# A four-layer transformer chain: weight chunks in a ring of four, own tiles for the second attention, one of its turns moved to VectorE, new engine orders

### What is the reference?

```python
x = L0_attn_x                                       # (16, 512, 256) f32
x = x + L0_attn(layernorm(x), ...)   # A: q,k,v projections; phi = silu + 1; per head (phi_k^T v), then phi_q @ kv; @ Wo.T + bo
x = x + L0_ffn(layernorm(x), ...)    # B: h = silu(x W1^T s1) * (x W2^T s2); h = gelu(h H1^T s); h = gelu(h H2^T s); h W3^T s3
                                     #    W1, W2: 1024x256, H1, H2: 1024x1024, W3: 256x1024, all ternary
x = x + L1_attn(layernorm(x), ...)   # C: softmax(q k^T / 16) v over 512 tokens, one head, @ w_out
x = x + tanh(layernorm(x) @ weight @ aux_weight1 @ aux_weight2 + bias)   # D
```

### Which lines change?

`hw` holds four chunks instead of eight. A slot that is freed by chunk j of a layer gets chunk j + 4 of the order h1 0..7, h2 0..7. In the first tile the other four chunks lie in a tile over the space that x's fourth slot and the second attention's new tiles take later. x has four slots. The second attention has its own `xn`, `turned` and `kv_b`. The first turn in C becomes T (VectorE, ScalarE copy, GpSimd subtraction), the second stays LT. The wait on `out_ready` moves from AKV to CQ. All five engines have new orders in the body; in END the order of TensorE is the old one.

```diff
-SLOTS = 3
+SLOTS = 4
+HELD = 4
@@ BODY plan: the first c:LT becomes c:T, placed after G2; c:CB before it @@
-        hw = sb("hw", [P, KH, KH, P], F32R)
+        hw = sb("hw", [P, HELD, KH, P], F32R)
...
+        x_at = -(-nc.sbuf_base // 32) * 32
         x = sb("x", [P, SLOTS, NB, D])
+        c_xn = sb("c_xn", [P, NB, D])
+        c_turned = sb("c_turned", [P, KD, S])
+        c_kv_b = sb("c_kv_b", [P, NB, D])
+        h_first = nc.alloc_sbuf_tensor_at("h_first", [P, KH - HELD, KH, P], F32R, offset=x_at + 4 * (SLOTS - 1) * NB * D)
+        def chunk_of(c, j):
+            return h_first[:, j - HELD] if in_first(c) and j >= HELD else hw[:, j % HELD]
+        def in_first(c):
+            return c.it is None and c.now.get("h_uses", 0) < KH
...
+        second = early._replace(xn=c_xn, turned=c_turned, kv_b=c_kv_b)
...
+            def land_chunk(name, j, first=False):
+                tile = h_first[:, j - HELD] if first and j >= HELD else hw[:, j % HELD]
+                sp.dma_start(tile.rearrange("p k n -> p (k n)").bitcast(F32), a["scratch_" + name][j])\
+                  .then_inc(h_loaded[j if first else j % HELD], 16)
...
-                    land_chunk("h2T" if kind == "G" else "h1T", j)
+                    if in_first(c):
+                        land_chunk("h2T", j, True)
+                    elif (kind == "G") == (j < HELD):
+                        land_chunk("h1T", (j + HELD) % KH)
+                    else:
+                        land_chunk("h2T", (j + HELD) % KH)
...
+            walk_first(part, SP_ORDERS)
+            sp.wait_ge(all_checked, 1)
+            sp.dma_start(x[:, SLOTS - 1], x_in[SLOTS - 1]).then_inc(x_loaded[SLOTS - 1], 16)
+            walk_rest(part, SP_ORDERS)
...
                 elif kind == "CQ":
                     dve.wait_ge(s[own.own + "xn_ready"], c.value(own.own + "xn_ready"))
+                    wait(dve, s[own.own + "out_ready"], c.value(own.own + "out_ready"))
...
                 elif kind == "AKV":
-                    if j == 0:
-                        wait(dve, s[own.own + "out_ready"], c.value(own.own + "out_ready"))
...
 PE_ORDERS "BODY"
-         H5 H6 H7 W0 W1 U0 a:AKV0 U1 a:AKV1 U2 a:AKV2 U3 a:AKV3 U4 U5 a:AS a:AQ U6 a:AM U7 G0a a:AO G0b c:LT G1a
-    c:CV     G1b c:CZ G2 c:CS0 G3a c:CS1 c:CP0 c:CS2 G3b c:CO0 c:CP1 c:CS3 G4a c:CO1 c:CP2 G4b c:CO2 c:CP3 G5a
-    c:CO3 G5b G6     c:LT G7 c:CFa H0a c:CFb H0b H1 H2 H3 H4
+         H5 H6 H7 W0 W1 U0 U1 a:AKV0 a:AKV1 a:AKV2 U2a U2b a:AKV3 U3a U3b U4a U4b U5 a:AS a:AQ a:AM U6 U7 G0a
+    a:AO G0b G1a c:CV c:CZ G1b G2a c:CS0 G2b c:CS1 G3a c:CP0 c:CS2 G3b c:CO0 c:CP1 c:CS3 G4a c:CO1 c:CP2 G4b
+    c:CO2 c:CP3 G5a c:CO3 G5b G6 G7 H0a H0b c:LT H1a H1b H2 c:CFa c:CFb H3 H4
 DVE_ORDERS "BODY"
-         a:AST H5 a:ANO a:Ta H6 H7 a:Tb W0 W1 c:CSTa U0 a:AKV0 U1 a:AKV1 c:CSTb U2 a:AKV2 U3 a:AKV3 U4 U5 a:AS
-    a:AQ U6 a:AM U7 c:CNO a:AO n:BST0 c:LT c:CQ G0 n:BST1 c:CV G1 c:CZ c:CS0 G2 c:CS1 c:CP0 c:CS2 c:CO0 c:CP1
-    c:CS3     c:CO1 c:CP2 G3 G4 c:CO2 c:CP3 n:BNO0 c:CO3 c:DSTa c:DSTb G5 c:DNO n:NT0a G6 c:LT n:NT0b G7 n:NTL0
-    n:BNO1     c:CF H0 n:NT1a H1 n:NT1b H2 n:NTL1 H3 H4
+         a:AST a:ANO H5 H6 a:Ta H7 a:Tb W0 W1 c:CSTa U0 c:CSTb a:AKV0 U1 a:AKV1 U2 a:AKV2 a:AKV3 U3 c:CNO U4
+    c:Ta a:AS U5 a:AQ U6 a:AM U7 c:Tb a:AO c:CQ n:BST0 n:BST1 c:CV G0 c:CZ n:BNO0 n:NT0a c:CS0 G1 c:CS1 n:NT0b
+    c:CP0 c:CS2 c:CO0 n:NTL0 c:CP1 c:CS3 G2 c:CO1 c:CP2 c:CO2 c:CP3 c:CO3 c:DSTa c:DSTb G3 n:BNO1 c:DNO G4 G5
+    n:NT1a G6 G7 c:LT H0 n:NT1b H1 c:CF H2 H3 n:NTL1 H4
 ACT_ORDERS "BODY"
-         H5 H6 H7 a:T U0 a:AKV0 U1 a:AKV1 U2 a:AKV2 U3 a:AKV3 U4 U5 a:AQ U6 a:AM U7 c:LT G0 G1 c:CV c:CZ G2
-    c:CS0 c:CP0 c:CS1 c:CS2 c:CP1 c:CS3 G3 c:CP2 G4 c:CP3 G5 G6 c:LT n:NT0 G7 c:CF H0 H1 H2 n:NT1 H3 H4
+         H5 H6 H7 a:T U0 a:AKV0 U1 a:AKV1 U2 a:AKV2 a:AKV3 U3 U4 U5 a:AQ U6 a:AM U7 c:T G0 c:CV c:CZ G1 c:CS0 G2
+    c:CP0 c:CS1 c:CS2 n:NT0 c:CP1 G3 c:CS3 c:CP2 c:CP3 G4 G5 G6 G7 H0 c:LT n:NT1 H1 c:CF H2 H3 H4
 POOL_ORDERS "BODY"
-         a:AST a:AB a:T U0 U1 c:CST U2 U3 U4 U5 U6 U7 c:CB n:BST0 n:BST1 c:DST c:CF
+         a:AST a:T U0 U1 c:CST U2 a:AB U3 U4 c:CB U5 U6 U7 c:T n:BST0 n:BST1 c:DST c:CF
 SP_ORDERS "BODY"
-         H5 H6 H7 G0 G1 G2 G3 G4 G5 G6 G7 H0 c:CF H1 H2 H3 H4
+         H5 H6 H7 G0 G1 G2 G3 G4 G5 G6 G7 H0 H1 H2 c:CF H3 H4
```

More of the change, by code:

```diff
@@ L149 @@
 PLAN = steps_from("""
[L150 to L153, removed]
+    H5 a:AST a:ANO H6 H7 W0 a:T W1 U0 c:CST U1 a:AKV0 a:AKV1 a:AKV2 U2 a:AKV3 U3 c:CNO U4 U5 a:AS a:AQ U6 a:AB
+    a:AM U7 G0 G1 G2 c:CB c:T a:AO c:CQ n:BST0 n:BST1 c:CV c:CZ n:BNO0 n:NT0 c:CS0 c:CS1 G3 c:CP0 c:CS2 c:CO0
+    n:NTL0 c:CP1 c:CS3 c:CO1 G4 c:CP2 c:CO2 c:CP3 c:CO3 c:DST n:BNO1 G5 c:DNO G6 n:NT1 G7 H0 c:LT H1 H2 c:CF H3
+    n:NTL1 H4""")
 def only(*whose):
@@ L173 @@
 LOOKS = [2 * KD * HID // LOOK, KH * HID // LOOK, *(KH * HID // LOOK // 4 for _ in range(4)), KH * D // LOOK]
-Own = namedtuple("Own", "ring own xn xt qz kv_b values prob_t cq sm")
+Own = namedtuple("Own", "ring own xn turned xt qz kv_b values prob_t cq sm")
 class Counts:
@@ L234 @@
     o:H5 o:H6 o:H7 o:W0 o:W1 U0 U1 U2 U3 U4 U5 U6 U7 G0 G1 G2 G3 G4 G5 G6 G7 H0 H1 H2 c:CST H3 c:CNO H4 H5 c:LT
-    H6 H7 c:CB W0 W1 d:CST c:CQ c:CV c:CZ d:CNO d:LT c:CS0 c:CS1 d:CB d:CQ d:CV c:CP0 c:CO0 d:CZ c:CP1 c:CO1
-    c:CS2 c:CS3 d:CS0 d:CS1 c:CP2 c:CO2 c:CP3 c:CO3 d:CP0 d:CO0 c:DST d:CS2 d:CP1 d:ES0 d:CO1 d:EN0 c:DNO d:CS3
-    d:ET0 c:LT d:ES1 d:EN1 d:CP2 d:EF0 c:CF d:CO2 d:ET1 d:EF1 d:ES2 d:CP3 d:EN2 d:CO3 d:ES3 d:ET2 d:EF2 d:EN3
+    H6 H7 W0 W1 d:CST d:CNO d:LT d:CB d:CQ c:CB c:CQ c:CV c:CZ c:CS0 c:CS1 c:CP0 d:CV d:CZ c:CO0 c:CP1 d:CS0
+    c:CO1 c:CS2 c:CS3 d:CS1 c:CP2 d:CP0 c:CO2 c:CP3 d:CO0 d:CS2 d:ES0 c:CO3 d:CP1 c:DST d:EN0 d:CO1 d:CS3 d:ET0
+    d:ES1 d:CP2 d:EN1 c:DNO d:EF0 d:CO2 d:ET1 c:LT d:CP3 d:EF1 d:ES2 c:CF d:EN2 d:CO3 d:ES3 d:ET2 d:EN3 d:EF2
     d:ET3 d:EF3""")
@@ L249 @@
     m:BT0 a:AKV3 m:BT1 CHECK0 U0 U1 U2 a:AS a:AQ U3 U4 U5 CHECK1 a:AM U6 U7 G0a a:AO G0b G1 G2 G3a FOLD0 G3b G4
-    G5a     CHECK2 G5b G6 CHECK3 G7 H0 H1a CHECK4 H1b H2 H3a CHECK5 CHECK6 H3b H4"""),
+    G5a CHECK2 G5b G6 CHECK3 G7 H0 H1a CHECK4 H1b H2 H3a CHECK5 CHECK6 H3b H4"""),
     "BODY": order_from("""
-         H5 H6 H7 W0 W1 U0 a:AKV0 U1 a:AKV1 U2 a:AKV2 U3 a:AKV3 U4 U5 a:AS a:AQ U6 a:AM U7 G0a a:AO G0b c:LT G1a
-    c:CV     G1b c:CZ G2 c:CS0 G3a c:CS1 c:CP0 c:CS2 G3b c:CO0 c:CP1 c:CS3 G4a c:CO1 c:CP2 G4b c:CO2 c:CP3 G5a
-    c:CO3 G5b G6     c:LT G7 c:CFa H0a c:CFb H0b H1 H2 H3 H4"""),
+         H5 H6 H7 W0 W1 U0 U1 a:AKV0 a:AKV1 a:AKV2 U2a U2b a:AKV3 U3a U3b U4a U4b U5 a:AS a:AQ a:AM U6 U7 G0a
+    a:AO G0b G1a c:CV c:CZ G1b G2a c:CS0 G2b c:CS1 G3a c:CP0 c:CS2 G3b c:CO0 c:CP1 c:CS3 G4a c:CO1 c:CP2 G4b
+    c:CO2 c:CP3 G5a c:CO3 G5b G6 G7 H0a H0b c:LT H1a H1b H2 c:CFa c:CFb H3 H4"""),
     "END": order_from("""
          o:H5 o:H6 o:H7 o:W0 o:W1 U0 U1 U2 U3 U4 U5 U6 U7 G0 G1 G2 G3 G4 G5 G6 G7 H0 H1 H2 H3 H4 H5 H6a c:LT H6b
-    H7     W0 W1 c:CV c:CZ     d:LT c:CS0 d:CVa c:CS1 d:CVb c:CP0 d:CZ c:CO0 c:CP1 d:CS0 c:CO1 c:CS2 c:CS3 d:CS1
-    c:CP2 d:CP0 c:CO2     c:CP3 d:CO0 d:CS2 c:CO3 d:CP1 d:CO1 d:CS3 d:ET0 d:CP2 d:EF0 d:CO2 d:ET1 c:LT d:CP3
-    d:EF1 c:CF d:CO3     d:ET2 d:EF2 d:ET3 d:EF3"""),
+    H7 W0 W1 c:CV c:CZ d:LT c:CS0 d:CVa c:CS1 d:CVb c:CP0 d:CZ c:CO0 c:CP1 d:CS0 c:CO1 c:CS2 c:CS3 d:CS1 c:CP2
+    d:CP0 c:CO2 c:CP3 d:CO0 d:CS2 c:CO3 d:CP1 d:CO1 d:CS3 d:ET0 d:CP2 d:EF0 d:CO2 d:ET1 c:LT d:CP3 d:EF1 c:CF
+    d:CO3 d:ET2 d:EF2 d:ET3 d:EF3"""),
 }
@@ L262 @@
     "FIRST": order_from("""
[L263 to L267, removed]
+         p:AST p:ANO PREP0 p:LT p:AKV0 SCALE p:AKV1 p:AKV2 a:ASTa p:AKV3 a:ASTb PREP1 f:TA0 p:AS p:AQ p:AM a:ANO
@@ L268 @@
+    p:AO a:LT m:BST0 m:BST1 a:AKV0 LOOK00 m:BNO0 a:AKV1 LOOK01 m:BT0 m:BNO1 a:AKV2 CHECK0 a:AKV3 m:BT1 f:TA1
+    f:TA2 U0 LOOK10 U1 U2 LOOK11 a:AS LOOK12 LOOK13 a:AQ U3 U4 U5 CHECK1 a:AM U6 WIDE U7 a:AO n:BST0 n:BST1 G0
+    G1 G2 LOOK20 G3 TAKE0 n:BNO0 G4 CHECK2 LOOK30 n:NT0a G5 n:NT0b G6 CHECK3 LOOK40 G7 n:NTL0 n:BNO1 H0 CHECK4
+    LOOK50 LOOK60 n:NT1a H1 CHECK5 CHECK6 n:NT1b H2 n:NTL1 H3 H4"""),
     "BODY": order_from("""
-         a:AST H5 a:ANO a:Ta H6 H7 a:Tb W0 W1 c:CSTa U0 a:AKV0 U1 a:AKV1 c:CSTb U2 a:AKV2 U3 a:AKV3 U4 U5 a:AS
@@ L270 @@
-    a:AQ U6 a:AM U7 c:CNO a:AO n:BST0 c:LT c:CQ G0 n:BST1 c:CV G1 c:CZ c:CS0 G2 c:CS1 c:CP0 c:CS2 c:CO0 c:CP1
-    c:CS3     c:CO1 c:CP2 G3 G4 c:CO2 c:CP3 n:BNO0 c:CO3 c:DSTa c:DSTb G5 c:DNO n:NT0a G6 c:LT n:NT0b G7 n:NTL0
-    n:BNO1     c:CF H0 n:NT1a H1 n:NT1b H2 n:NTL1 H3 H4"""),
+         a:AST a:ANO H5 H6 a:Ta H7 a:Tb W0 W1 c:CSTa U0 c:CSTb a:AKV0 U1 a:AKV1 U2 a:AKV2 a:AKV3 U3 c:CNO U4
+    c:Ta a:AS U5 a:AQ U6 a:AM U7 c:Tb a:AO c:CQ n:BST0 n:BST1 c:CV G0 c:CZ n:BNO0 n:NT0a c:CS0 G1 c:CS1 n:NT0b
@@ L273 @@
+    c:CP0 c:CS2 c:CO0 n:NTL0 c:CP1 c:CS3 G2 c:CO1 c:CP2 c:CO2 c:CP3 c:CO3 c:DSTa c:DSTb G3 n:BNO1 c:DNO G4 G5
+    n:NT1a G6 G7 c:LT H0 n:NT1b H1 c:CF H2 H3 n:NTL1 H4"""),
     "END": order_from("""
```

(82 more changed lines are left out.)

11 lines of the change are left out of this document (6 added, 5 removed).

### Where does the old version spend its time?

One profiled execution on the slowest core, in us unless ns is written; L12 is line 12 of the kernel. 1 busy time (PEld: TensorE's weight loads), 2 busy tenths in 40 slices (PEclk: granted clock), 3 DMA queues, 4 the chain that ended last, 5 costly groups with the idle time before them and its releaser, 6 DMA issues.

```text
span 1944.8 us, 27379 instructions
## 1 busy us (share of the span) xinstructions
PE 1911.3 (98%) x10170; PEld 1633.5 (84%) x10170; DVE 1345.7 (69%) x3183; ACT 782.1 (40%) x1258; POOL 403.4 (21%) x344
## 2 busy tenths in 40 slices
...
GB/s 371 185 115 33 130 34 82 114 44 131 33 77 107 52 144 22 87 87 55 141 33 110 54 72 124 33 130 35 85 109 44 136 27 84 101 55 130 80 7 23
DMA packets 59241, 171.10 MB, mean 88 GB/s; under 512 B 5296, under 2 KB 25520, under 8 KB 58928
## 3 DMA queue, kind: packets, MB, share of 16 engines
q1 hardware_dynamic: 59104, 169.25, 25.8%
...
## 4 chain that ended last, share of the span: by engine, by line
PE 82%; DVE 7%; ACT 6%; POOL 2%; issue 2%; SPq 0%; DMA 0%; ACTq 0%; DVEq 0%
PE ffn_fill L1152 44%; PE att_fill L1083 23%; PE ffn_fill L1083 11%; DVE turned L801 3%; POOL xt_lo L686 2%; PE att_fill L1170 1%; PE att_fill L1283 1%; DVE sm L908 1%; DVE prob_t_lo L903 1%; ACT whole L1013 1%; ACT L1044 1%; ACT L1013 1%; ACT act_hi L1015 1%; ACT kv_b L1044 1%; ACT prob_t_hi L1048 1%
## 5 line engine op out<-in xcount | busy, mean ns | idle before, releaser
L1152 PE MATMUL ffn_fill<-act_hi,hw 128*128 128x512 f32 x2048 | 804.0, 393 | 0.0
L1152 PE MATMUL ffn_fill<-act_lo,hw 128*128 128x512 f32 x2048 | 798.6, 390 | 0.0
L1152 PEld LDWEIGHTS ffn_fill<-act_lo,hw 128*128 128x128 f32 x2048 | 384.7, 188 | 76.6
L1152 PEld LDWEIGHTS ffn_fill<-act_hi,hw 128*128 128x128 f32 x2048 | 384.7, 188 | 76.5
L1013 ACT ACTIVATE whole<-ffn_fill,scales 128x512 f32<-128x512 f32 x256 | 175.6, 686 | 425.4 <-PE ffn_fill L1152 425.0
L840 DVE TENSOR_TENSOR act_lo<-whole,act_hi 128x512 fp32r<-128x512 f32 x256 | 185.4, 724 | 225.5 <-ACT act_hi L1015 222.5
L681 POOL TENSOR_TENSOR act_lo<-whole,act_hi 128x512 fp32r<-128x512 f32 x128 | 166.6, 1301 | 248.5 <-DVE act_hi L836 247.9
L1083 PE MATMUL ffn_fill<-half_hi,w 128*128 128x512 f32 x512 | 203.5, 398 | 2.7 <-DVE wz_lo L946 2.7
L1083 PE MATMUL ffn_fill<-half_lo,w 128*128 128x512 f32 x512 | 200.7, 392 | 0.0
L1015 ACT ACTIVATE act_hi<-whole 128x512 fp32r<-128x512 f32 x256 | 161.7, 632 | 8.2
L818 DVE STREAM_TRANSPOSE turned_b<-xn_b 32x128 f32<-32x128 f32 x480 | 145.1, 302 | 6.7
...
## 6 DMA issues: line engine op xcount, KB each, us to landing
hw<-scratch_h1T SPq DMA_DIRECT2D x128, 512.0 KB, 3.4
hw<-scratch_h2T SPq DMA_DIRECT2D x128, 512.0 KB, 3.2
...
```

The costliest lines, as they stand in the source:

```text
L1152: last = pe.matmul(bank[:], view(hw[:, j, k, :]), view(moving[:, k, :]), start=k == 0 and half == 0, stop=k == KH - 1 and half == 1)
```

### How long did it take before?

| | |
|---|---|
| time, median of 3 | 1947.64 us (1947.63 to 1947.72) |
| the profiled execution | 1946.51 us, span 1944.8 us |
| TensorE matmul busy | 1911.3 us (98%) |
| VectorE busy | 1345.7 us (69%) |
| ScalarE busy | 782.1 us (40%) |
| GpSimd busy | 403.4 us (21%) |
| DMA | 171.10 MB moved, 25.8% of 16 engines' span on queue 1 |
| one chunk of h1 or h2 (512 KB), issue to landing | 3.4, 3.2 us |
| mean granted TensorE clock | 0.997 |
| chain of waits, share by engine | PE 82%, DVE 7%, ACT 6%, POOL 2%, issue 2% |

### Faster or slower?

Run time went up by 0.53%.

The changed kernel takes 1957.69 us (median of 5, 1955.43 to 1960.15), the kernel before 1947.63 us: 1.0053 of it, 95% interval 1.0043 to 1.0064. It is slower by about 10 us.

A forecast was written before the change was run, and what follows sets the result against it. The prediction took TensorE to bound the kernel: 1947.6 - 12 (transposes gone) - 4 (xt_lo wait gone) + 4 (waits for added VectorE work) = about 1936 us, range 1926 to 1962 us.

The forecast's parts named there:

- TensorE bounds the kernel, so only its work and its waits count: From 150 to 1830 us TensorE is busy 1666 of 1680 us; only its work or waits can move the time.
- Eight transposes of 0.87 us leave each of 14 bodies, 12 us: Second attention's first turn of the normalised tile leaves TensorE: eight transposes, 0.87 us in each of 14 bodies, 12 us.
- The wait for the first attention's xt_lo goes, 4 us: In the bodies, the later first AKV should remove TensorE's xt_lo wait, 3.8 us or about 4 in all.
- The ring of four chunks costs nothing: A slot reloads three chunks, about 11 us, before its use, against 3.4 us to land; should cost nothing.
- The added VectorE work costs 0.3 us of waiting a body, 4 us in all: Around AS and CV, between no wait and 3 us a body; likeliest 0.3 us, 4 us in all.
- the strongest way to a slower kernel: VectorE late with AS, last U and turn; TensorE waits 2.5 us more a body at AM and CV; about 1970 us.
- TensorE's rings hold four banks of lead: TensorE has four banks of lead per ring, so 0.3 us of waiting a body was taken as likeliest.
- The window that the forecast chose, 842 to 880 us: Where the normalisation and half of the turn come in, VectorE is already busy 32.1 of 38 us.

The follow-up runs named there:

- the structure alone: Only the ring of four chunks, four x slots and the second attention's own tiles, against the kernel before; old body orders, turn on TensorE: 1947.16 us, 1.0001.

### Why was the prediction wrong?

The main cause of the measured slowdown is that the turn was moved onto VectorE where VectorE had no room for it: with that turn alone put back on TensorE the kernel took 1941.95 us instead of 1957.69 us. Between the end of W and CV, the second attention's products with the turned tile, VectorE was busy 29.2 of 35.5 us before and 35.65 of 36.8 us after, and TensorE waits at the end of it for the turned tile, 1.5 us a body. With 3.05 us of that turn left out in 13 bodies this wait is gone and the kernel took 1933.68 us.

The steps named below are those of the two attentions on TensorE: AS is phi_k^T v, AM multiplies it by Wo, AO multiplies phi_q by the result, and CV is as said.

1. "TensorE bounds the kernel, so only its work and its waits count": held. It is busy 1666 of 1680 us in the bodies before, and the change of the time is the change of its waits (about 22 us more, net) less the 12 us of work taken from it.

2. "Eight transposes of 0.87 us leave each of 14 bodies, 12 us": held, as an amount of work. TensorE's order lost those eight transposes, and nothing else was taken from it. With 3.05 us of VectorE's turn left out, the same TensorE order ran a body in 117.8 us, 0.6 below that with the turn on TensorE (118.43). That is short of 0.87 us, and the run has a wait for kv at AM that the other doesn't have.

3. "The wait for the first attention's xt_lo goes, 4 us": held, and the size is in part luck. With the new orders and the turn left on TensorE the kernel took 1941.95 us, 5 us less than with the ring and tiles alone (1947.16 us). That is the net of more than was forecast: from 200 to 1700 us three waits of 13.1 us in all are gone, xt_lo's 3.8 us among them, and a new one of 9.5 us came, at AO.

4. "The ring of four chunks costs nothing": held. With the structure alone the kernel took 1947.16 us, 1.0001 of before.

5. "The added VectorE work costs 0.3 us of waiting a body, 4 us in all": this is the step that failed, as a size. The forecast named the place and the mechanism, and gave waits at AM and CV as the strongest way to a slower kernel, with 2.5 us a body. In the profile they stand mostly at CV (1.5 us a body) and AO (0.5), and 0.2 us at AM. It then took 0.3 us as likeliest, on the ground that TensorE's rings hold four banks of lead. Putting the turn on VectorE made a body 0.94 us longer (119.37 against 118.43) though 0.87 us of TensorE's work went: 1.8 us of waiting a body, 25 us in 14 bodies by the traces and 15.7 + 12 = 28 us by the times. The lead of the banks didn't help: none of TensorE's listed waits in the bodies is for a free bank, all are for data. AM needs VectorE's answer to AS, AO that to AM, and CV needs the turned tile through VectorE, ScalarE and GpSimd. In one body the second half of the turn began at 887.07 us, right behind the last U, and CV could begin at 894.16 us.

6. The trace of the kernel before could have warned. The window that the forecast chose, 842 to 880 us, ends before CV. From the end of W to CV (852.1 to 887.6 us) VectorE had 35.5 - 29.2 = 6.3 us to spare, its normalisation for the second attention already counted. The turn takes it 3.56 + 3.60 = 7.2 us. The subtraction of 1.3 us that leaves VectorE for GpSimd, which the forecast doesn't count, would make that fit, but it comes too late: the turn must end 3.5 us before CV, and up to there, 884.1 us, VectorE had only 32.0 - 26.9 = 5.1 us to spare. Putting off what CV doesn't need (AO's addition and the first statistics, 1.8 us) gives 6.8 us, still short of 7.2 us, and only if VectorE never waits for another engine. It came to that: 32.25 of 33.37 us busy, and CV late. That VectorE had 34 us to spare over the whole body said nothing.

7. What the forecast had no term for: durations that depend on GpSimd. The new order puts the two bias additions of 2.7 us each between the U steps. Beside one of them qz_hi, VectorE's high part of phi_q, took 1.51 us instead of 0.43 us; beside GpSimd's subtraction behind it qz_lo, the low part, took 1.67 us instead of 0.69 us. With these additions narrowed to 8 columns the kernel took 1943.42 us, 14 us less, without any work taken from VectorE; qz_hi was short again (418 ns mean) and qz_lo was not (1176 ns). This is what shorter additions would give back, and not a second cause of the same size beside the turn: other VectorE instructions were long in the kernel before and are shorter now (the addition to xn 1165 ns before and 776 ns after, the second attention's normalisation 525 and 409 ns). Whether the additions would cost as much with the turn on TensorE is not shown, as no run had both changes; with the turn on TensorE qz_hi was longer still (1503 ns mean) at 1941.95 us.

The Trainium skill states in "SBUF — State Buffer", section "Who interferes with whom", that VectorE's two-port modes, and its instructions with two SBUF inputs against a GpSimd instruction that reads SBUF, contend with GpSimd for a shared pair of ports, and that whoever comes second blocks until the other has finished. By that rule an instruction of VectorE that starts during a bias addition ends after it; the trace agrees, with qz_hi from 879.91 to 881.42 us beside a bias addition from 878.44 to 881.14 us. The transposes, which have one SBUF input, took 426 to 442 ns, though GpSimd was at work beside the whole first half of them. That a port is what the two engines share is shown by no run here.

The Trainium skill's "VectorE: DVE Perf Modes", section "Rules for kernel authors", advises TensorE for a 128x128 transpose that may go to PSUM. The runs here agree at this place of this kernel: 0.87 us of TensorE's time for a tile of 128 x 1024 against 7.2 us of VectorE's.

What stays open: whether another place for VectorE's turn would pay. With 3.05 us of it left out the kernel took 1933.68 us; no order with the whole turn was tried that comes near this.
